# Local attention layers: rotation and squares by PSUM bank, the head norms' iteration split up, weights loaded tile by tile

**Trace summary.** The page is one execution under the profiler, slowest core; times in us unless marked ns, Lnnn a source line. Parts: engine busy times, 40 slices in busy tenths (PEclk is TensorE's granted clock), DMA queues, the critical chain, the costliest instruction groups (busy, mean ns, idle before and its releaser), DMA issues. The chain is left out here.

```text
span 1162.2 us, 46149 instructions; the slowest of 8 cores (1141.6 to 1162.2 us)
## 1 busy us (share of the span) xinstructions
PE 991.3 (85%) x19344; PEld 806.4 (69%) x19344; DVE 784.5 (67%) x1876; ACT 803.1 (69%) x2248; POOL 310.9 (27%) x415
## 2 busy tenths in 40 slices
PE   6876699889998899988999889999899998987636
PEld 4655578777877687876878777878777876876412
DVE  2774667767776778775777658786677776773573
ACT  2752568777887788776778768887678787786312
POOL 0002243323232333332232323332333333220023
PEclk9996999999999999998999999999899999998756
DMA  7204444433445443436343454434373434230000
GB/s 238 88 1 89 93 92 88 89 68 80 89 89 136 110 93 77 92 77 175 67 96 80 83 146 96 93 78 91 68 188 79 93 76 93 58 75 2 1 0 10
DMA packets 37647, 99.79 MB, mean 86 GB/s; under 512 B 9888, under 2 KB 11040, under 8 KB 37312
## 3 DMA queue, kind: packets, MB, share of 16 engines
q0 software_dynamic: 15360, 50.34, 23.6%
q1 hardware_dynamic: 22080, 46.49, 15.1%
HBM read 21.04 MB, written 0.26 MB: 18 GB/s over the span
## 5 line engine op out<-in xcount | busy, mean ns | idle before, releaser
L1070 ACT ACTIVATE loc_probs<-loc_scored,loc_ebias,loc_rnorm 128x64 f32<-128x64 f32 x768 | 298.2, 415 | 4.7 <-DVE loc_ebias L1222 4.7
L829 PE MATMUL loc_projected<-loc_hs,loc_wqk 128*128 128x128 f32 x1536 | 200.5, 285 | 30.7 <-ACT loc_sq L1051 23.3
L829 PEld LDWEIGHTS loc_projected<-loc_hs,loc_wqk 128*128 128x128 f32 x1536 | 186.4, 198 | 42.2 <-ACT loc_sq L1051 31.7
L776 POOL DMA_DIRECT2D loc_ks<-loc_msin x96 | 84.3, 1006 | 396.5 <-DVE loc_msin L1184 386.6
L1070 ACT ACTIVATION_READ_ACCUMULATOR loc_probs<-loc_scored,loc_ebias,loc_rnorm 128x1 f32 x768 | 166.3, 216 | 0.0
L776 POOL DMA_DIRECT2D loc_qr<-loc_msin x96 | 83.3, 1015 | 211.0 <-DVE loc_msin L1184 211.0
L1051 ACT ACTIVATE loc_sq<-loc_projected 128x1024 f32<-128x1024 f32 x96 | 99.7, 1039 | 53.7 <-DVE loc_msin L1184 46.9
L1184 DVE SCALAR_TENSOR_TENSOR loc_msin<-loc_projected,loc_params,loc_tab 128x1024 f32<-128x1024 f32 x96 | 122.3, 1274 | 0.0
L892 PE MATMUL loc_mixed<-loc_wv,loc_hs 128*64 128x512 f32 x384 | 93.0, 605 | 30.7 <-DVE loc_o L1238 30.7
L1175 DVE SCALAR_TENSOR_TENSOR loc_ks<-loc_projected,loc_params,loc_tab 128x1024 f32<-128x1024 f32 x48 | 61.6, 1283 | 67.3 <-PE loc_projected L829 67.3
L1096 ACT ACTIVATE loc_oT<-loc_projected 128x1024 f32<-128x1024 f32 x48 | 49.2, 1026 | 81.9 <-PE loc_projected L926 81.7
(11 more groups left out here) (265 smaller groups left out, 1994.8 us busy)
## 6 DMA issues: line engine op xcount, KB each, us to landing
loc_ks<-loc_msin POOLq DMA_DIRECT2D x96, 256.0 KB, 4.1
loc_qr<-loc_msin POOLq DMA_DIRECT2D x96, 256.0 KB
loc_veven<-loc_vodd SPq DMA_DIRECT2D x192, 64.0 KB
loc_veven<-loc_vodd SPq DMA_DIRECT2D x96, 128.0 KB
loc_wqk<-wqk_dram SPq DMA_DIRECT2D x12, 512.0 KB, 8.0
loc_wv<-wv_dram SPq DMA_DIRECT2D x6, 512.0 KB, 8.9
loc_wo<-wo_dram SPq DMA_DIRECT2D x6, 512.0 KB, 9.6
loc_tab<-tables_dram SPq DMA_DIRECT2D x1, 2048.0 KB, 11.4
```

Of the source, the lines that this page charges most:

```text
L776: pool.dma_start(there, msin[i][half:P:2, :], accum_op=ALU.add).then_inc(swap_ready[i], 16)
L829: ins = nc.tensor.matmul(projected[:, p // 4, (p % 4) * UNIT:(p % 4 + 1) * UNIT], wqk[u.layer % 2][:, 1 - i, p * P:(p + 1) * P], hs[u.n % ...
L1070: ins = nc.scalar.activation(probs[u.odd][:, p, hp, :], scored[:, hp, p * 2 * WIN:(p + 1) * 2 * WIN], ACT.Exp, bias=ebias[u.odd][:, k:k + ...
```

**Starting point.**

- median of 3 executions: 1176.46 us (1172.06 to 1186.21)
- profiled execution: its own time: 1164.03 us
- profiled execution: span of the slowest core: 1162.2 us (cores 1141.6 to 1162.2)
- TensorE matmul busy (PE): 991.3 us, 85%
- TensorE weight load busy (PEld): 806.4 us, 69%
- ScalarE busy (ACT): 803.1 us, 69%
- VectorE busy (DVE): 784.5 us, 67%
- GpSimd busy (POOL): 310.9 us, 27%

**Reference program.**

```python
...
        def local_attention(q, k, v):
            b, h, n, d = q.shape
            w = WINDOW
            nw = n // w
...
            bk2, bv2 = (look(bk), look(bv))
...
            sim = jnp.einsum('bhwie,bhwje->bhwij', bq, bk2) * QK_SCALE
            sim = jnp.where(mask, -jnp.finfo(sim.dtype).max, sim)
            attn = jax.nn.softmax(sim, -1)
            out = jnp.einsum('bhwij,bhwje->bhwie', attn, bv2)
            return out.reshape(b, h, n, d)

        def attn_layer(x, Wqkv, qs, ksc, Wo):
...
            q = l2norm(q) * qs
            k = l2norm(k) * ksc
...
            q = q * cos * scale + rotate_half(q) * sin * scale
            inv = 1.0 / scale
            k = k * cos * inv + rotate_half(k) * sin * inv
            out = local_attention(q, k, v)
            out = out.transpose(0, 2, 1, 3).reshape(b, n, INNER)
            return out @ Wo
...
        for i in range(DEPTH):
            x = attn_layer(shift_tokens(x), Wqkv[i], q_scale[i], k_scale[i], Wo[i]) + x
            x = ffn_layer(shift_tokens(x), ln_g[i], ln_b[i], W1[i], b1[i], W2[i], b2[i]) + x
        return x
...
    h = _layernorm(x, axis=-1) * (1 + ca) + sa
    x = x + ga * _L0_attn_ref(h, ...)
    h = _layernorm(x, axis=-1) * (1 + cb) + sb
    x = x + gb * _L0_ffn_ref(h, ...)
...
    x = x + ga * _L1_attn_ref(h, ...)
...
    x = x + gb * _L1_ffn_ref(h, ...)
    return x
```

**Modification.**

- The projection, both rotation products and the squares work on one PSUM bank (half of the heads) at a time, instead of both. A bank of the queries' projection waits only for the squares of that bank of the keys.
- The squares of the keys and of the queries follow the rotation of their bank. In VectorE's rotation of the queries the wait for their squares is gone.
- ScalarE's queue takes the keys' squares after the fifth and the seventh exponential of the first half of the heads, where they stood after all eight.
- The iteration `newton` is cut into a first guess and three rounds, which stand ahead of and between the row maxima, and ahead of the keys' rotation. VectorE's `residual` now stands ahead of `outputs`.
- GpSimd widens the key scales ahead of the two exchanges of halves.
- The weights of the layer after next are loaded tile by tile, each in the step in which its last use is over. The queue of SyncE first waits for the queries' exchange of halves.

```diff
+    def load(self, sp, layer, names=("wk", "wq", "wv", "wo", "w1", "w2")):
         src = lambda name: self.t[name][layer]
         b = layer % 2
-        sp.dma_start(self.wqk[b][:, 1, :], src("wqk")[:, 1, :]).then_inc(self.wk_ready[b], 16)
-        sp.dma_start(self.wqk[b][:, 0, :], src("wqk")[:, 0, :]).then_inc(self.wq_ready[b], 16)
...
+            def refill(u, users, names):
+
+                if u is None or u.place < UPS - 1 or u.layer + 2 >= DEPTH:
+                    return
+                for done, per, k in users:
+                    after(sp, done, u.n, per, k)
+                own_wait(sp, passed)
+                weights.load(sp, u.layer + 2, names)
+
+            def swapped(u):
+
+                if u is not None:
+                    sp.wait_ge(swap_ready[QUERIES], SWAP * (u.n + 1))
+                    own_wait(sp, passed)
+
             def step(at):
+                swapped(at(2))
+                refill(at(2), ((qk_ps, 4, 4),), ("wk",))
+                refill(at(3), ((qk_ps, 4, 4),), ("wq",))
+                refill(at(4), ((v_ps, 1, 1),), ("wv",))
+                refill(at(6), ((wo_ps, 1, 1),), ("wo",))
+                refill(at(LAST_STAGE), ((ff_ps, 1, 1), (y_ps, 1, 1)), ("w1", "w2"))
                 even_windows(at(2))
-                u = at(LAST_STAGE)
-                if u is not None and u.place == UPS - 1 and u.layer + 2 < DEPTH:
-
-                    after(sp, y_ps, u.n)
-                    own_wait(sp, passed)
-                    weights.load(sp, u.layer + 2)
...
+                after(pool, rot, u.n, 8, 4 * i + 4)
...
                 key_tail(at(2))
                 inverse_deviations(at(6))
+                widen_key_scales(at(2))
                 halves_across(KEYS, at(1))
                 tokens(at(0))
-                widen_key_scales(at(2))
                 halves_across(QUERIES, at(1))
...
+            def project(i, half, u):
+                if u is None:
+                    return
+                if half == 0:
+                    after(pe, hs_ready, u.n)
+                    after(pe, (wk_ready, wq_ready)[i][u.layer % 2], u.layer // 2, 16, 16)
+                for p in range(4 * half, 4 * half + 4):
+                    ins = nc.tensor.matmul(projected[:, half, (p % 4) * UNIT:(p % 4 + 1) * UNIT], wqk[u.layer % 2][:, 1 - i, p * P:(p + 1) * P],
                                            hs[u.n % 3][:, :], start=True, stop=True)
...
+                after(pe, sq_ready, u.n, 4, 4)
...
-                    vacated(pe, ((rot, at(2), 4, 4), (oT_ready, at(6), 1, 1)))
+                    vacated(pe, ((sq_ready, at(2), 4, 4), (oT_ready, at(6), 1, 1)))
                     outputs_across(at(5))
...
-                    project(KEYS, at(1))
+                    vacated(pe, ((oT_ready, at(5), 1, 1), (sq_ready, at(2), 4, 4)))
+                    project(KEYS, 0, at(1))
+                    project(KEYS, 1, at(1))
...
-                    vacated(pe, ((sq_ready, at(1), 2, 1),))
-                    project(QUERIES, at(1))
+                    for half in range(2):
+                        vacated(pe, ((sq_ready, at(1), 4, half + 1),))
+                        project(QUERIES, half, at(1))
...
+            def square(i, half, u):
+                if u is None:
+                    return
+                after(act, rot, u.n, 8, 4 * i + 2 * half + 2)
+                if half == 0:
+                    after(act, norm_ps, u.n - 1)
+                nc.scalar.activation(sq[:, i, 512 * half:512 * half + 512], projected[:, half, :], ACT.Square).then_inc(sq_ready, 1)
...
                 h_out(at(6))
-                exponentials(0, (0, PAIRS), at(3))
-                square(KEYS, at(1))
+                exponentials(0, (0, 5), at(3))
+                square(KEYS, 0, at(1))
+                exponentials(0, (5, 7), at(3))
+                square(KEYS, 1, at(1))
+                exponentials(0, (7, PAIRS), at(3))
                 exponentials(1, (0, PAIRS), at(3))
-                square(QUERIES, at(1))
+                square(QUERIES, 0, at(1))
+                square(QUERIES, 1, at(1))
...
+            def rotate_cos(i, half, u):
+                if u is None:
+                    return
+                after(dve, qk_ps, u.n, 4, 2 * i + half + 1)
                 if i == KEYS:
-                    after(dve, qk_ps, u.n, 2, 1)
                     after(dve, kr_ready, u.n - 2)
                 else:
-                    after(dve, sq_ready, u.n, 2, 2)
                     after(dve, sim_ps, u.n - 2)
-                k, at = 1 - i, u.place * UNIT
-                nc.vector.scalar_tensor_tensor((ks, qr)[i][u.odd][:, :, :], grouped(projected), params[:, u.layer, k:k + 1],
-                                               bcast_mid(tab[:, 2 * k, at:at + UNIT], PAIRS), ALU.mult, ALU.mult).then_inc(rot, 1)
-
-            def rotate_sin(i, u):
+                k, at, part = 1 - i, u.place * UNIT, slice(4 * half, 4 * half + 4)
+                nc.vector.scalar_tensor_tensor((ks, qr)[i][u.odd][:, part, :], projected[:, half, :].rearrange("p (g t) -> p g t", g=4), params[:, u.layer, k:k + 1],
...
+            def newton_guess(u):
+                if u is None:
+                    return
+                y, v = rnorm[u.odd][:, :], norm[:, :]
                 after(dve, exp_ready, u.n - 2, 2, 2)
                 after(dve, key_wide_ready, u.n - 2)
                 nlink.start(NEWTON * u.n)
-                newton_rsqrt(nc, nlink, rnorm[u.odd][:, :], norm[:, :], ntmp[:, :], rnorm_ready)
-                dve.wait_ge(rnorm_ready, count(u.n))
+                nlink(nc.vector.tensor_scalar(y.bitcast(I32), v.bitcast(I32), -0.5, RSQRT_MAGIC, ALU.mult, ALU.add))
+                nlink(nc.vector.scalar_tensor_tensor(ntmp[:, :], y, -0.5, v, ALU.mult, ALU.mult))
+
+            def newton_round(i, u):
+                if u is None:
+                    return
+                y, v = rnorm[u.odd][:, :], norm[:, :]
+                if i:
+                    nlink(nc.vector.scalar_tensor_tensor(ntmp[:, :], y, -0.5, v, ALU.mult, ALU.mult))
+                nlink(nc.vector.tensor_tensor(ntmp[:, :], ntmp[:, :], y, ALU.mult))
+                ins = nc.vector.scalar_tensor_tensor(y, ntmp[:, :], 1.5, y, ALU.add, ALU.mult)
+                if i < 2:
+                    nlink(ins)
+                else:
+                    ins.then_inc(rnorm_ready, 1)
...
                 reciprocals(at(4))
+                norms_in(at(2))
+                newton_guess(at(2))
                 maxima(0, at(3))
                 ln_normed(at(6))
+                newton_round(0, at(2))
                 maxima(1, at(3))
                 residual_ffn(at(7))
-                rotate_cos(KEYS, at(1))
-                rotate_sin(KEYS, at(1))
+                newton_round(1, at(2))
+                newton_round(2, at(2))
+                for half in range(2):
+                    rotate_cos(KEYS, half, at(1))
+                    rotate_sin(KEYS, half, at(1))
                 if at(1) is not None and at(1).n == 0:
                     later_ln.vector_rstd(dve, 1, ln_small)
-                norms_in(at(2))
-                newton(at(2))
+                residual(at(5))
                 outputs(at(4))
-                residual(at(5))
-                rotate_cos(QUERIES, at(1))
-                rotate_sin(QUERIES, at(1))
+                for half in range(2):
+                    rotate_cos(QUERIES, half, at(1))
+                    rotate_sin(QUERIES, half, at(1))
```

More of the change, by code:

```diff
@@ L588, in start @@
             sp.dma_start(dst, self.t[name]).then_inc(self.consts, 16)
-    def load(self, sp, layer):
+    def load(self, sp, layer, names=("wk", "wq", "wv", "wo", "w1", "w2")):
         src = lambda name: self.t[name][layer]
         b = layer % 2
-        sp.dma_start(self.wqk[b][:, 1, :], src("wqk")[:, 1, :]).then_inc(self.wk_ready[b], 16)
-        sp.dma_start(self.wqk[b][:, 0, :], src("wqk")[:, 0, :]).then_inc(self.wq_ready[b], 16)
[L595 to L598, removed]
+        if "wk" in names:
+            sp.dma_start(self.wqk[b][:, 1, :], src("wqk")[:, 1, :]).then_inc(self.wk_ready[b], 16)
+        if "wq" in names:
+            sp.dma_start(self.wqk[b][:, 0, :], src("wqk")[:, 0, :]).then_inc(self.wq_ready[b], 16)
+        if "wv" in names:
+            sp.dma_start(self.wv[b][:, :, :], src("wv")).then_inc(self.wv_ready[b], 16)
+        if "wo" in names:
+            sp.dma_start(self.wo[b][:, :, :], src("wo")).then_inc(self.wo_ready[b], 16)
+        if "w1" in names:
+            sp.dma_start(self.w1[b][:, :], src("w1")).then_inc(self.w1_ready[b], 16)
+        if "w2" in names:
+            sp.dma_start(self.w2[b][:, :, :], src("w2")).then_inc(self.w2_ready[b], 16)
 class TailWeights:
@@ L757, in tokens @@
                 after(pool, xa_done, u.n)
-                after(pool, qk_ps, u.n - 3, 2, 2)
+                after(pool, qk_ps, u.n - 3, 4, 4)
                 after(pool, v_ps, u.n - 3)
@@ L771, in halves_across @@
                     return
```

(40 more changed lines are left out.)

**Predicted.** TensorE was taken to bound the kernel; 46 us of closed gaps less about 9 us of added cost gave 37 us, with unsteady steps 40 us off 1176.5: 1136 us, range 1112 to 1168.

**After the run.** Faster: a run takes 3.4% less time than it did.

| | kernel before | changed kernel |
|---|---|---|
| median of 10 executions | 1174.26 us (1159.63 to 1200.64) | 1134.27 us (1119.75 to 1205.36) |
| ratio of the times | | 0.9659, 95% interval 0.9591 to 0.9727 |
| span of the slowest core, profiled | 1162.2 us | 1117.3 us |
| span, median of the 8 cores | 1148.7 us | 1114.5 us |
| PE, DVE, ACT busy, slowest core | 991.3, 784.5, 803.1 us | 988.6, 797.5, 811.1 us |

The change made the kernel 3.4% faster. TensorE's work is the same; VectorE and ScalarE have 13 and 8 us more of it. In the profiles of the second, third and fourth experiment some cores had a lower granted clock than the rest for a time (0.88 to 0.93 in the mean, where the others had 0.93 to 0.96), so what is read from these profiles is that of undisturbed cores or stretches, or a median that the others set.

The account below looks back on a forecast made before the run.

Parts of the forecast that it names:

- TensorE bounds the kernel, and only its gaps can close: Local layers' steady part: TensorE busy 819.6 of 900 us; no matmul is taken away, 1.75 us of gaps a step.
- The values' gap: TensorE ahead of the value projection: 30.7 us waiting for VectorE's outputs, expected to close; 0.73 us in the step shown.
- the query projection's: TensorE ahead of the query projection: 15.6 us waiting for the keys' squares, expected to close; 0.42 us in the step shown.
- The outputs start about 1.5 us sooner: VectorE's outputs: without the norms' read and Newton chain ahead of them, start about 1.5 us sooner, behind the residual.
- The iteration ahead of the keys' rotation: VectorE: Newton rounds placed before the keys' rotation start it perhaps 0.4 us later, idle time being shorter than the chain.
- Squares by halves and behind the rotation: ScalarE: split squares pay a fixed cost twice and wait for rotations; 0.2 us a step counted for all added delays.
- The tile-wise loads: Weight loads issued tile by tile: counted as nothing.
- The sum: Whole kernel: 37 us plus a few for the unsteady steps, 40 us off 1176.5, or 1136 us.
- The steady term: Local layers' steady steps: 46 us of gaps less about 9 us of added cost gives 37 us.
- The rest: Unsteady steps: a few us more, bringing the saving to 40 us.
- The way to be slower: TensorE's norms wait some 1.2 us in each of 46 steps for ScalarE's late query squares: 1192 us; slower 0.06.

Follow-up runs that it names:

- second: Kernel before with only VectorE's iteration and residual order and GpSimd's order of the change; 1152.49 to 1176.85 us beside 1164.50 to 1190.30 us, no ratio.
- third: Changed kernel with all six weight tiles of a layer loaded at one place again; 0.9735 of the kernel before (0.9640 to 0.9830).
- fourth experiment: Changed kernel with the query projection's first bank waiting for both banks of the keys' squares; 0.9728 of the kernel before (0.9606 to 0.9849).

**Why the prediction was right, and where its reasons were not.**

The prediction was 1136 us, and 1134.27 us were measured, 0.9659 (0.9591 to 0.9727) of the kernel before. The main cause of the gain is the work by PSUM bank. (The steady steps are counted here from the first unit's scaled keys to the last one's, the fill from the centring of the second half's layer norm to the first scaled keys, as medians of the cores.) With the bank-wise projection, rotation and squares kept and the norms' iteration and the order of the query squares put back as before, the 47 steady steps took 884.9 us, as in the changed kernel (885.9 us) and against 909.2 us before, and the fill of the pipeline 24.6 us against 31.5 us before and 23.0 us in the changed kernel. With the iteration moved alone they took 899.6 us (cores 0 to 3) and 31.3 us.

The kernel that shows this kept two more parts of the change. One is the tile-wise loads; with these alone put back in the changed kernel, its steps were 18.2 us, as in the changed kernel, wherever the granted clock had not fallen (to 0.81, with steps of 20.6 us). The other is ScalarE's new place for the keys' squares, amid the exponentials; no run takes it apart from the work by bank. The new place alone would not have brought the squares sooner: before the change ScalarE, done with the exponentials ahead of them, already stood idle until both banks were rotated (slowest core, a row of the kernel before):

```profile
560.02 1.02 ACT L1051 ACTIVATE loc_sq<-loc_projected 128x1024 f32<-128x1024 f32 x1 [0.56 <-DVE loc_msin L1184]
```

- **TensorE bounds the kernel, and only its gaps can close.** Right. Its busy time stayed (991.3 and 988.6 us) and its gaps in the steady part fell from 80.4 us in 900 us to 46.5 us in 860 us.
- **The values' gap closes because the iteration leaves its place, the query projection's because its squares come by bank; the two add up.** Both gaps closed in the changed kernel (30.7 to 1.4 us and 15.6 to 0 us), but the reasons given were not sufficient, and this step failed. The two gaps are not two independent sums. With the iteration moved alone, the values no longer wait, but the query projection waits 0.74 us a step in place of 0.42, and the step takes 18.4 us. With bank-wise work alone (squares ahead of the rotation, iteration late) the values' wait falls as well, from 0.73 to 0.30 us in a step, since the keys' rotation, the iteration and the outputs all start about 0.9 us sooner: 18.2 us. Both together with the squares ahead give no more than bank-wise work alone: 803.9 against 802.9 us for the 42 steps from the fifth to the 46th. And with the changed kernel's query projection made to wait for both banks of squares again, 24.8 us of TensorE's wait came back and the steps stayed at 18.2 us. In exchange the norms started 2.89 us behind the values, as before the change, where the changed kernel takes 3.35 us because they wait for ScalarE's exponentials and squares. So by then ScalarE's work sets when the norms start, and a gap of TensorE ahead of that point costs nothing.
- **The outputs start about 1.5 us sooner without the iteration ahead of them.** Over-sized: they start 0.74 us behind the query projection in place of 1.45 us, and the projection itself 0.42 us sooner, so some 1.1 us.
- **The iteration ahead of the keys' rotation starts it perhaps 0.4 us later.** Right: from the start of the feed-forward residual to the rotation of the keys it took 1.79 us before and 2.11 us after, 0.32 us more.
- **Squares by halves and behind the rotation cost 0.2 us a step.** Right for the norms' wait: 8.9 us over some 44 steps, 0.2 us each. But the key scales start later as well, and from the values to the norms TensorE takes 0.46 us a step more (2.89 to 3.35 us).
- **The tile-wise loads are worth nothing.** Not contradicted: with the loads put back the ratio was 0.9735 (0.9640 to 0.9830), against 0.9659 of the whole change; a difference of up to 1.7% is not excluded by the ratio.
- **The sum.** 37 us were forecast for the steady steps and a few for the rest. The steady term was over-sized: on the median core the 47 steps gave 23.3 us. The most frequent step fell from 18.9 to 18.2 us, but 42 times 0.7 us would be 29.4 us for steps 5 to 46, and they gave 21 us (823.4 to 802.4): the long steps at the changes of layer did not get shorter. The rest was under-sized: the fill alone gave 8.4 us. On the slowest cores, which set the time, the 47 steps gave 34.5 us, since the slowest core of before lost 12 us more than its fellows' median (921.0 against 909.2 us); why it did was not tested. The total came out near because these errors have opposite signs, and that is luck. (The steps are those of one profiled execution of each kernel. The span of the kernel before on its median core was 1148.7 us in that one and 1148.3 us or more in every other on record, so the 23.3 us may be at the low end.)
- **The way to be slower: norms waiting 1.2 us a step for late query squares, for 1192 us.** The mechanism is what bank-wise work with the squares behind the rotation does as long as the iteration stands behind the keys' rotation: the norms waited 1.27 us in the step read, and that kernel took 1194.13 us, 1.0178 (1.0026 to 1.0329) of the kernel before. That the two times agree is chance: 1.2 us a step in place of the 0.2 us already counted adds 46 us to 1136 us, which is 1182 us and not 1192 us, and in that kernel the values waited again too, 0.46 us in the step read. In this change the move of the iteration repairs what the move of the squares would cost; it adds nothing to bank-wise work that leaves the squares in place.

Two pages of the Trainium skill bear on this. The Trainium skill, page "PSUM — Partial Sum Buffer", section "PSUM bank collisions raise a hardware error", has it that two engines may not use one bank in the same partitions at a time, while different banks are free, so that semaphores should guard PSUM by bank. The trace agrees with what follows for a handover by bank: during the fill the keys' rotation starts after a wait of 2.26 us for its first bank, where it waited 3.75 us for both. The Trainium skill, page "TensorE: Matmul & The Clock Gate", section "Architectural detail: the array is 16× 32×32, not 1× 128×128", calls the queues of ScalarE and VectorE strictly first in, first out. The trace agrees: with the iteration put back, the outputs start at 580.70 us, right behind the iteration that began after the norms' read at 578.18 us, and the query rotation, the squares and TensorE's norms queue up behind them.

**What to carry to other kernels.**

Where two engines hand a PSUM tile to each other in turn, hand it over bank by bank: the reader starts after half of the writer's work, and everything behind it in the reader's queue moves forward. Here that was worth more than moving a chain of small instructions out of the way: 24.3 us of the 47 steps and 6.9 us of the fill, against some 9 us of the steps and hardly anything of the fill. Do not add up waits of one engine as if each could be had by itself; put each one back alone and see whether the period changes. Compare sums of steps, and not the most frequent step alone: two kernels whose most frequent steps differed by 0.3 us differed by 1.5 us over 42 steps. Before an instruction is moved behind another engine's work, follow what waits for it: the squares behind the rotation made the norms wait 1.27 us in a step, and the step 1.3 us longer (19.5 against 18.2 us), until the iteration was moved too.

**What was not expected of the hardware.**

- Cutting an instruction in two was cheap: two rotations of 512 columns start 0.66 us apart, so a pair takes 1.32 us where one of 1024 took 1.20 us from start to start. ScalarE's squares went from 1040 ns to 2 x 607 ns.
- At each change of layer both kernels have two long steps (19 to 25 us in place of 18 to 19), whether the weights are loaded at one place or tile by tile. The profile puts part of the waits in them down to "issue"; what they are stays open, and it wasn't tried.
